# A decoder block on one core: grouped loads in the preparation, float32r parts in the segment attention, the expert table on ScalarE

## What was changed

The preparation's loads are put on two queues (SyncE's and ScalarE's) with a semaphore for each group, and each engine waits for the groups that it uses. The float32 weight of the segment layer is loaded in six pieces behind them, into memory that the attention layers use later. The size sum moves ahead of the sine arguments, the transposed context uses two PSUM banks, the masks are copied by one operation each, and ScalarE takes the ternary weights and GpSimd the fill of `values` and `stack`. In the segment layer weight and normalised input are split into a float32r high and low part, and each product becomes three float32r matmuls (high x high, high x low, low x high); statistics, normalisation and transposes are made step by step, two steps ahead, and the hardware loop becomes a written-out one. In the expert layer VectorE adds a 24 x 8 table and ScalarE spreads it.

```diff
...
@@ -136,6 +138,8 @@
     chip["conv_ws"] = conv_ws = keep("conv_ws", [128, 3, CHUNKS])
 
     chip["stack"] = stack = keep("stack", [128, STACKS, HEADS // 2, 2, SEQ], BF16)
+    chip["w_raw"] = stack[:, 2:4].bitcast(F32).rearrange("p a h n s -> p (a h n s)")[:, 0:3 * HEADS * A_DK]
+    chip["w_in"] = [nc.alloc_semaphore(f"w_in{i}") for i in range(3)]
     chip["values"] = values = keep("values", [128, 2, 2, HEADS, 32])
...
         filled = sem("filled")
+        masks_in = sem("masks_in")
         mask_ready, mask_T, cols_ready, crossT, tern_ready, ternT, sums = (
             sem("mask_ready"), sem("mask_T"), sem("cols_ready"), sem("crossT"), sem("tern_ready"), sem("ternT"), sem("sums"))
         size_ready, folded, sines = sem("size_ready"), sem("folded"), sem("sines")
         by_d_ready, pool_chain = sem("by_d_ready"), sem("pool_chain")
         dve_chain, act_done, dve_done = sem("dve_chain"), sem("act_done"), sem("dve_done")
...
+        matrices = [(raw[:, n, :], a[k]) for n, k in enumerate(
             ("L0_xattn_Wq", "L0_xattn_Wk", "L0_xattn_Wv", "L0_xattn_Wo",
              "L1_xattn_wq", "L1_xattn_wk", "L1_xattn_wv", "L1_xattn_wo_w"))]
+        matrices += [
+            (raw_w1[:], a["L1_ffn_w1"].rearrange("(c p) d -> p c d", p=128)),
+            (raw_w2[:], a["L1_ffn_w2"]),
+            (raw_qkv[:], a["L1_attn_qkv_kernel"]),
+        ]
+        small = [(mask[:], a["mask_1x1xSxS2_bk0"].rearrange("a b (h p) k -> p (a b h) k", p=128)),
+                 (pos_i[:], a["pos_S2"].rearrange("(o n) -> o n", o=1).broadcast_to([128, SEQ]))]
...
-            (mask[:], a["mask_1x1xSxS2_bk0"].rearrange("a b (h p) k -> p (a b h) k", p=128)),
-            (pos_i[:], a["pos_S2"].rearrange("(o n) -> o n", o=1).broadcast_to([128, SEQ])),
+        ]
+        kept = [
             (router_w[:], a["L0_ffn_Wg"]),
...
@@ -208,20 +218,26 @@
 
             @block.sync
             def _(sp):
-                sp.dma_start(table[:], a["table"][:, 0:KEPT_COLS]).then_inc(loaded, 16)
-                sp.dma_start(masks[:], a["table"][:, KEPT_COLS:TABLE_COLS]).then_inc(loaded, 16)
-                sp.dma_start(x[:], a["x"].rearrange("b (t p) d -> p (b t) d", p=128)).then_inc(loaded, 16)
+                sp.dma_start(table[:], a["table"][:, 0:KEPT_COLS]).then_inc(table_in, 16)
                 for dst, src in small:
-                    sp.dma_start(dst, src).then_inc(loaded, 16)
+                    sp.dma_start(dst, src).then_inc(rows_in, 16)
                 sp.dma_start(ctx_rows[:], a["ctx_1024"].rearrange("b (t p) d -> p (b t) d", p=128)).then_inc(ctx_in, 16)
-
-            everything = 16 * (3 + len(small))
+                sp.dma_start(x[:], a["x"].rearrange("b (t p) d -> p (b t) d", p=128)).then_inc(rest_in, 16)
+                for dst, src in kept:
+                    sp.dma_start(dst, src).then_inc(rest_in, 16)
+
+                for i in range(3):
+                    for piece in W_PIECES[2 * i:2 * i + 2]:
+                        sp.dma_start(chip["w_raw"][:, 512 * piece:512 * piece + 512],
+                                     a["L0_attn_W_qkv"][:, 512 * piece:512 * piece + 512]).then_inc(chip["w_in"][i], 16)
+                sp.wait_ge(rest_in, 16 * (1 + len(kept)))
 
             @block.tensor
             def _(pe):
                 mm = nc.tensor.matmul
-                pe.wait_ge(loaded, everything)
+                pe.wait_ge(table_in, 16)
                 pe.wait_ge(filled, 3)
+                pe.wait_ge(raw_in, 16 * len(matrices))
...
+                pe.wait_ge(sums, 1)
+                mm(psC[:, 0:2], ones[:], size_sum[:], start=True, stop=True).then_inc(size_ready, 1)
                 pe.wait_ge(ctx_in, 16)
                 for i in range(4):
-                    if i:
-                        pe.wait_ge(ctx_ready, i)
+                    if i >= 2:
+                        pe.wait_ge(ctx_ready, i - 1)
                     for t in range(4):
-                        ins = nc.tensor.transpose(psX[:, 128 * t:128 * t + 128], ctx_rows[:, 4 * i + t, :], chip["ident"])
+                        ins = nc.tensor.transpose(psX[i % 2][:, 128 * t:128 * t + 128], ctx_rows[:, 4 * i + t, :], chip["ident"])
                     ins.then_inc(ctx_full, 1)
-                pe.wait_ge(sums, 1)
-                mm(psC[:, 0:2], ones[:], size_sum[:], start=True, stop=True).then_inc(size_ready, 1)
...
             @block.scalar
             def _(act):
+                for dst, src in matrices:
+                    act.dma_start(dst, src).then_inc(raw_in, 16)
+                act.dma_start(masks[:], a["table"][:, KEPT_COLS:TABLE_COLS]).then_inc(masks_in, 16)
                 act.wait_ge(crossT, 1)
...
@@ -277,10 +297,14 @@
                     ins = act.activation(c["w_out"][:], psA[:, n + 3, :], ACT.Copy)
                 for i in range(4):
                     act.wait_ge(ctx_full, i + 1)
-                    act.activation(ctxT[:, 2 * i:2 * i + 2, :].rearrange("p b s -> p (b s)"), psX[:], ACT.Copy).then_inc(ctx_ready, 1)
+                    act.activation(ctxT[:, 2 * i:2 * i + 2, :].rearrange("p b s -> p (b s)"), psX[i % 2][:], ACT.Copy).then_inc(ctx_ready, 1)
                 act.wait_ge(folded, 1)
                 act.activation(c1["sin"][:], ang[:], ACT.Sin).then_inc(sines, 1)
                 act.activation(c1["cos"][:], fold[:], ACT.Sin).then_inc(sines, 1)
+                act.wait_ge(ternT, 1)
+                act.activation(w1_tern[:].rearrange("p (c h) -> p c h", c=CHUNKS), psT[:, 0:CHUNKS, :], ACT.Copy)
+                act.activation(w2_tern[:], psT[:, CHUNKS:2 * CHUNKS, :], ACT.Copy).then_inc(act_done, 1)
+                act.wait_ge(act_done, 1)
 
...
+                dve.wait_ge(rows_in, 16 * len(small))
 
                 for n, k in enumerate("qk"):
                     by_d = rows["b" + k][:].rearrange("o (h d) -> o d h", d=DK)
@@ -319,6 +344,11 @@
                                             1.0, -HIDDEN_SCORE, ALU.subtract, ALU.mult)
                 ins.then_inc(mask_ready, 1)
 
+                dve.wait_ge(raw_in, 16 * len(matrices))
+                for n, src in enumerate((raw_w1[:].rearrange("p c d -> p (c d)"), raw_w2[:])):
...
-                for n, src in enumerate((raw_w1[:].rearrange("p c d -> p (c d)"), raw_w2[:])):
-                    link(dve.tensor_scalar(mag[:, n, :], src, -1.0, None, ALU.mult))
-                    link(dve.tensor_tensor(mag[:, n, :], mag[:, n, :], src, ALU.max))
-                dve.reduce_sum(size_sum[:], mag[:], AX.X).then_inc(sums, 1)
                 dve.wait_ge(size_ready, 1)
...
+                dve.wait_ge(masks_in, 16)
                 for dst, src in ((c1["tri_q"], "tri_q"), (c1["tri_k"], "tri_k"), (own["tri_q"], "own_tri_q"),
                                  (own["tri_k"], "own_tri_k"), (seg_mask_b, "seg_mask")):
-                    for i in range(4):
-                        dve.tensor_copy(dst[:, i, :], mask_of[src])
+                    wide = dst[:].shape[-1]
+                    dve.tensor_copy(dst[:], mask_of[src].unsqueeze(1).broadcast_to([128, 4, wide]))
...
-                dve.wait_ge(ternT, 1)
-                dve.tensor_copy(w1_tern[:].rearrange("p (c h) -> p c h", c=CHUNKS), psT[:, 0:CHUNKS, :])
-                dve.tensor_copy(w2_tern[:], psT[:, CHUNKS:2 * CHUNKS, :])
                 dve.wait_ge(sines, 2)
                 link(dve.tensor_scalar(c1["sin"][:], c1["sin"][:], chip["rot_sign"], None, ALU.mult))
...
+    product = ((0, 0), (0, 1), (1, 0))
     in_slot = (2, 2, 2, 2, 2, 2, 2, 2)
-    body, at = [("xs", 1, 0)], 0
+    body, at = [("ln", 2, 0)], 0
...
+        if u == 1:
+            body.append(("xn", 2, 0))
         if u in (2, 4, 6):
             body.append(("pv", 0, u // 2 - 1))
-    body += [products[at], products[at + 1], ("pv", 0, 3), ("out", 0, 0), ("heads", 0, 3)] + products[at + 2:] + [("out", 0, 1)]
-    first = [("xs", 0, 0)] + [("chunk", 0, c) for c in range(NCH // 2)]
+    body += [products[at], products[at + 1], ("pv", 0, 3), ("out", 0, 0), ("heads", 0, 3)] + products[at + 2:] + [("out", 0, 1), ("xT", 2, 0)]
+    first = [("ln", 0, 0), ("xn", 0, 0), ("ln", 1, 0), ("xT", 0, 0), ("xn", 1, 0)] + [("chunk", 0, c) for c in range(NCH // 2)]
...
-    def run(engine, do):
+    first += [("chunk", 0, c) for c in range(10, NCH)] + [("v", 0, n) for n in range(NV)] + [("xT", 1, 0)]
+
+    def run(do):
 
         for what, ahead, n in first:
-            do(what, n, (None, 0))
-        with engine.Fori(0, STEPS // 2 - 1) as it:
-            for half in range(2):
-                for what, ahead, n in body:
-                    do(what, n, (it, half + ahead))
-        for step in (STEPS - 2, STEPS - 1):
+            do(what, n, ahead)
+        for step in range(STEPS):
             for what, ahead, n in body:
                 if step + ahead < STEPS:
-                    do(what, n, (None, step + ahead))
-
-    def at_start(s):
...
+        w_high, w_low = w_part = [sb(f"w_{i}", [128, 3 * HEADS * A_DK], F32R) for i in ("high", "low")]
```

(191 more changed lines are left out.)

169 lines of the change are left out of this document (60 added, 109 removed).

## What the kernel has to compute

```python
x = x + _L0_attn_ref(_layernorm(x), g_norm, W_qkv, W_out, pm)     # segment attention, 16 heads of 64
...
def _L0_attn_ref(seq, g_norm, W_qkv, W_out, pm):
    x = seq * rsqrt(mean(seq * seq) + eps) * g_norm
    q, k, v = split(x @ W_qkv, 3)              # 128 -> 3 x 1024
    q = q * cos + _rotate_half(q) * sin        # k likewise
    # segments of 64 tokens; 16 learned keys and values are put before each
    scores = einsum('bhid,bhjd->bhij', q, k) * dh ** (-0.5)
    attn = softmax(where(mask, scores, NEG_INF))
    return einsum('bhij,bhjd->bhid', attn, v).reshape(...) @ W_out
...
x = x + _L0_ffn_ref(...)                       # 8 experts, 2 chosen for each token
```

## Baseline

| | |
|---|---|
| time, median of 3 runs | 1307.24 us (1303.45 to 1307.63) |
| the profiled execution: its time, its span | 1308.03 us, 1306.2 us |
| mean granted TensorE clock, share of full speed | 0.881 |
| busy, share of the span: TensorE / VectorE / ScalarE / GpSimd | 77% / 61% / 52% / 31% |
| 100 to 200 us, busy: TensorE / VectorE / ScalarE / GpSimd | 96.21 / 66.02 / 65.65 / 73.68 us |
| float32 chunks (L685): busy, mean of one pass | 91.1 us in 256 passes, 444 ns |
| GpSimd's sine product (L531) | 128 of 780 ns |
| the expert table on GpSimd (L1555, L1557) | 1884 and 1887 ns |

### Profiler output for the unedited kernel

One profiled execution on the slowest core, in us unless ns is written; L12 is line 12 of the kernel. 1 busy time (PEld: TensorE's weight loads), 2 busy tenths in 40 slices (PEclk: granted clock), 3 DMA queues, 4 the chain that ended last, 5 costly groups with the idle time before them and its releaser, 6 DMA issues. The chain is left out here.

```text
span 1306.2 us, 25103 instructions
## 1 busy us (share of the span) xinstructions
PE 1005.1 (77%) x9215; PEld 611.0 (47%) x9217; DVE 801.0 (61%) x2009; ACT 679.5 (52%) x1433; POOL 401.9 (31%) x506
## 2 busy tenths in 40 slices
PE   2269999999837888958999998438777778792784
PEld 2235777777723434425676676213334335341343
DVE  5646666666236676537777866535466657657565
ACT  1116666666522565647787786325555555561221
POOL 0057777777233121024421212511113222201000
PEclk9969999999867999978899999567889889996976
DMA  5400000000023222012000000252342422300001
GB/s 142 74 9 2 2 1 0 0 0 2 2 39 51 36 39 38 4 49 65 17 1 1 1 1 1 33 74 40 38 57 37 59 43 43 51 3 1 1 0 32
DMA packets 52303, 35.45 MB, mean 27 GB/s; under 512 B 12599, under 2 KB 49644, under 8 KB 52076
## 3 DMA queue, kind: packets, MB, share of 16 engines
q1 hardware_dynamic: 52204, 34.14, 15.4%
HBM read 11.51 MB, written 1.05 MB: 10 GB/s over the span
## 5 line engine op out<-in xcount | busy, mean ns | idle before, releaser
L1213 DVE TENSOR_REDUCE self_peak<-self_scores 128x4 f32<-128x1024 f32 (+1 forms) x96 | 116.6, 1222 | 93.8 <-PE self_scores L1264 93.7
L1122 ACT ACTIVATE self_probs<-self_scores 128x1024 f32<-128x1024 f32 x96 | 98.3, 1024 | 97.8 <-PE self_scores L1264 95.9
L579 ACT ACTIVATE seg_probs<-seg_scores,seg_neg_peak 128x80 f32<-128x80 f32 x256 | 80.5, 327 | 82.5 <-DVE seg_neg_peak L640 82.5
L531 POOL TENSOR_TENSOR seg_swapped<-seg_swapped,table 128x256 f32<-128x256 f32 x128 | 99.8, 780 | 68.4 <-DVE seg_swapped L637 68.4
L1700 DVE TENSOR_TENSOR moe_h_low<-moe_h,moe_h_high 128x512 fp32r<-128x512 f32 x128 | 86.9, 687 | 51.8 <-ACT moe_h_high L1610 51.3
L1213 DVE TENSOR_REDUCE cross_peak<-cross_scores 128x4 f32<-128x1024 f32 x64 | 77.9, 1223 | 38.5 <-PE cross_scores L1264 37.5
L1601 ACT ACTIVATE moe_h<-moe_h,b 128x512 f32<-128x512 f32 x128 | 84.3, 659 | 24.4 <-PE moe_h L1754 20.6
L685 PE MATMUL seg_proj<-seg_xs,seg_w_qkv 128*128 128x256 f32 x256 | 91.1, 444 | 7.6 <-ACT seg_xs L563 6.3
L1122 ACT ACTIVATE cross_probs<-cross_scores 128x1024 f32<-128x1024 f32 x64 | 65.4, 1023 | 49.2 <-PE cross_scores L1264 49.0
L1610 ACT ACTIVATE moe_h_high<-moe_h 128x512 fp32r<-128x512 f32 x128 | 76.6, 599 | 4.0
L1573 POOL TENSOR_TENSOR moe_acc<-moe_scaled,moe_acc 128x512 f32<-128x512 f32 x28 | 36.3, 1295 | 133.3 <-DVE moe_scaled L1712 133.2
(11 more groups left out here) (407 smaller groups left out, 2627.6 us busy)
## 6 DMA issues: line engine op xcount, KB each, us to landing
stack<-cross_part SPq DMA_DIRECT2D x96, 64.0 KB
self_raw<-self_part SPq DMA_DIRECT2D x96, 64.0 KB
stack<-self_part SPq DMA_DIRECT2D x96, 64.0 KB
moe_raw<-in_L_ffn_W SPq DMA_DIRECT2D x16, 256.0 KB, 2.6
seg_w_qkv<-in_L_attn_W_qkv SPq DMA_DIRECT2D x1, 1536.0 KB
self_v_raw<-self_vT SPq DMA_DIRECT2D x16, 64.0 KB
out<-x SPq DMA_DIRECT2D x1, 1024.0 KB
self_y_raw<-self_oT_own SPq DMA_DIRECT2D x32, 24.0 KB
```

Source lines behind the costliest of these rows:

```text
L531: pool.tensor_tensor(swapped[:, r, :], swapped[:, r, :], chip["seg_sin"], ALU.mult).then_inc(sin_ready, 1)
L579: ins = act.activation(probs[:, r, i, :], scores[n % 2][:, A_KEYS * i:A_KEYS * i + A_KEYS], ACT.Exp, bias=neg_peak[:, r, i:i + 1], accum_o ...
L1122: act.activation(probs[:, u % RING, :], pairs[pair_of["exp", g, n]][:], ACT.Exp, scale=w["scale"])\
L1213: dve.reduce_max(to, heads, AX.X).then_inc(max_free, 1)
```

## On the chip

Run time went down by 3.0%.

| | before | after |
|---|---|---|
| time, median of 4 runs each, taken side by side | 1306.05 us (1303.45 to 1307.63) | 1267.02 us (1264.68 to 1270.14) |
| ratio after / before, 95% interval | | 0.970 [0.968, 0.972] |
| span of the profiled execution, mean granted clock | 1306.2 us, 0.881 | 1262.8 us, 0.881 |

The change takes 39 us of the median and 43.4 us between the two profiled spans. The mean granted clock is the same, so the traces can be laid beside each other.

A forecast was written before the change was run, and what follows sets the result against it. The prediction took TensorE's passes to set the segment step of about 32.5 us. Savings of 15, 10, 14 and 5 us sum to 44 us, from about 1306 to 1263 us, 8 in 10 between 1246 and 1283.

The forecast's parts named there:

- Preparation: Kernel start: loads in groups let VectorE's chain begin near 10 us and end near 34 instead of 49.1: 15 us off.
- Start of the segment layer: Before the first projection: weights loaded earlier and two tiles prepared leave about 10 of 20 us: 10 us off.
- Steady steps: Segment layer: cheaper float32r passes on TensorE, with GpSimd's floor near 26 us; 2 us for 7 steps: 14 us off.
- Expert layer: Start of the expert layer: normalisation takes 6.66 us beside GpSimd's table, 1.4 us elsewhere: 5 us off.
- The way to the slower side: Segment chunks: unhidden 0.19 us weight loads make 128 chunks cost 90 us more, time about 1365 us; chance of slower 0.05.

## Afterwards

### Why the prediction was right, and where its steps were not

The time fell from 1306 to 1267 us; 1263 was predicted. The main cause is the start: the first projection chunk on TensorE begins at 37.67 us instead of 69.95, which is 32.3 of the 43.4 us between the two spans. The expert layer gave 7.6 us, the segment layer's steps 7.5 us, and the self attention and second cross attention took 6.5 us back. That the total came out so close is partly luck: the terms of the start and the expert layer were too small, that of the steps too large, and the loss in the later layers was not in the sum.

- **Preparation, predicted 15 us, measured 19.7.** The mechanism held: VectorE had stood until 21.67 us behind one wait for all loads. With that one wait put back into the new kernel, VectorE starts at 19.71 us, the preparation ends 10.65 us later, and the time rises by 10.4 us, to 1277.45. Of the other 9.1 us, 7.1 are the shorter chain: from VectorE's first operation to its last it is 20.3 us when no load holds it, against 27.4 us before (the 4.8 us wait for the size sum is gone, copies moved to ScalarE, masks copied by one operation each). The last 2.0 us are that all loads are in at 19.71 instead of 21.67 us. The term was too small because the chain was taken as too long: it was let run from near 10 to near 34 us, 24 us, and after one copy at 5.08 us it runs from 9.20 to 29.33 us, 20.1 us.
- **Start of the segment layer, predicted 10 us, measured 12.6.** It was put down to the early weight load and to two prepared tiles instead of 16, with the 1.5 MB load as the last wait of the old start. That reading was wrong. In the kernel before, the packets of the 1.5 MB weight (12,288 bytes each) end at 59.4 us, and ScalarE copies the last transposed tiles until 64.43 us. The 3.91 us for which it then waits before it scales the weight are for the output weight, whose load counted on the same semaphore:

```profile
68.34 1.06 ACT L556 ACTIVATE seg_w_qkv<-seg_w_qkv 128x1024 f32<-128x1024 f32 x1 [3.91 <-DMA seg_w_out<-in_L_attn_W_out]
```

In the new kernel the output weight has a semaphore of its own, and this wait is gone. With the 1.5 MB load moved back behind the preparation the first chunk came 2.3 us later (39.97 us); the time, 1269.65 us, does not differ clearly from the 1267.02 of the full change. By difference about 6 us are left for the two tiles prepared instead of 16. Neither that nor the semaphore was undone by itself.
- **Steady steps, predicted 2 us for each of seven (14 us), measured 0.78 for each of steps 1 to 6, and 2.8 us in the filling and step 0.** This is the step that failed, in two ways. First, TensorE's own saving was mis-sized: 0.4 us were expected of each of four value products and 0.1 of each of 16 query and key chunks, 3 us in all. The 1.1 us of a value product were the duration of its matmul records. From start to start it held TensorE for 0.86 us in float32 and holds it for 0.73 in float32r, a saving of 0.13 us. A chunk went from 0.54 to 0.48 us in the mean, where 0.5 and 0.37 were counted. That makes about 1.5 us a step, and putting float32 back into the new schedule costs 1.22. Second, the passes of TensorE were taken to set the step because it showed over 96% busy. They do not set it alone. With a third of the passes of these products left out (2.8 us of a step), the step fell by only 0.75 us and TensorE still showed 88.5 us busy in 95: busy time with overlapping, modelled ends hides waits. In the chunk part (from the first chunk of a step to its first value product), two thirds of a step, TensorE and VectorE run each other close. The change took 1.8 of the 2.4 us for which VectorE waited there for TensorE, and put 2.0 us of statistics and normalisation into that place, which the prediction counted on TensorE alone (0.5 us of transposes).
- **Why relief of one engine gives so little there.** With the 2.0 us of normalisation moved ahead of the steps the chunk part went from 21.8 to 21.5 us; with fewer passes alone to 21.54; with both to 21.1, and more slots between VectorE and GpSimd changed nothing (21.1). With both, TensorE shows 20.1 and VectorE 20.0 us busy of 21.1; what sets the rest was not separated. VectorE's multiply of the probabilities takes 0.49 us when GpSimd does nothing or only fills memory, and up to 1.07 us beside GpSimd's multiplies and sums, longest when it starts together with one of them. In the kernel after, 57 of these 64 multiplies overlap such an operation: the 51 that began while one was running ended 0.34 or 0.35 us after it, and the six that began first took 0.49 us. GpSimd works on a chunk for about 1.6 us almost without a gap, so an earlier VectorE waits longer. The Trainium skill, "SBUF — State Buffer", section "Who interferes with whom", says that a VectorE operation with two SBUF inputs contends with a GpSimd operation that reads SBUF and not with one that only writes it, and that a VectorE operation in a two-port mode, which a scalar one can enter, contends with GpSimd too, where whichever issues first blocks the other. The trace agrees: the multiplies are stretched beside GpSimd's multiplies and sums and not beside its fill, and the normalisation of two tiles takes 1.57 us in the steps and 0.60 with GpSimd idle.
- **Expert layer, predicted 5 us, measured 7.6.** The cause was right, and the size was too small. With the table put back on GpSimd the normalisation takes 6.66 us again instead of 1.12, the layer 7.7 us more, and the time is 1274.59 us, 7.6 us more, of which the noise of the times can make a part. The 2 us beyond the normalisation's 5.5 were not separated; GpSimd's split of the first weights, which stood behind the 3.8 us of the table, now starts 4.0 instead of 6.6 us into the layer.
- **The way to the slower side** was that a 256-column float32r pass could not hide its 0.19 us weight load, and a chunk would take 1.2 us. It did not happen: the second and third pass hold TensorE for 0.12 us each, the first for 0.22, and a chunk takes 0.44 to 0.55 us.
- **What the sum did not have.** The self attention and the second cross attention, which are not touched, take 6.5 us more (3.7 against a second profile of the kernel before): GpSimd's wait for reordered values grew from 24.2 to 30.9 us. Three kernels that had the normalisation ahead of the segment steps had 21.5 to 21.9 us there, two profiles of the kernel before 24.2 and 24.0. Its cause stays open. The last segment step is 2.7 us shorter, but with the same segment code it was 27.3 us in another kernel and 24.7 in this one, so that is not counted as a gain of the change.

### What to carry to other kernels

One wait for all loads at the head of a kernel is worth breaking up when the first consumer needs one small tensor: here what the preparation gained by that reached the end in full. Two loads on one semaphore are the same fault in small, as their first user waits for both. Cost a matmul by the distance from its start to the next start, not by its duration, and before a busy share is read as "this engine sets the step", sum the other engine's operations over the same stretch, with the work that the change moves there. Keep GpSimd's operations away from short VectorE operations on SBUF data that stand on the critical path.

### What the runs showed of the hardware that was not expected

- Less work for TensorE went with a longer stretch at the lower clock. With two products instead of three the granted clock was 0.66 from 64 to 75 us and 0.50 (1.2 GHz, the lower level) from 75 to 90 us, where three products had 0.95 and 1.00, although TensorE was about as busy from 64 to 75 us (8.82 against 8.53 us). From 90 to 112 us the three kernels with two products had 0.65, 0.50 and 0.62, and the six other new kernels all 1.00. Filling and step 0 took 75.1 us instead of 65.2 with two products alone, and 84.3 instead of 73.2 with the normalisation ahead as well; the 11.1 us lost there are more than the 0.8 us that each of the six later steps won, and the kernels with two products were not faster than the one with three.
- Four VectorE operations that take 1.12 us together took 6.66 us beside four GpSimd operations of 1.89, 1.89, 1.26 and 1.26 us: each ended 0.08 or 0.09 us after one of these.
- A wait for reordered values in an untouched layer was 21.5, 24 or 31 us, much the same in all profiles of one program and of its near relatives; no run showed why.
